# Delta attention on 32 by 32 tiles, with heads in row groups and state steps of 128x64

### What does this kernel compute?

```python
q = (x @ Wq).reshape(B, L, 8, 32); k = (x @ Wk).reshape(B, L, 8, 32)
k = k / max(norm(k), 1e-12); v = silu(x @ Wv); beta = sigmoid(x @ Wb)
def step(S, (qt, kt, vt, bt)):          # for each token; S is 32x32 for each head
    Sk = einsum('bhk,bhkv->bhv', kt, S)
    S = S + einsum('bh,bhk,bhv->bhkv', bt, kt, vt - Sk)
    ot = einsum('bhk,bhkv->bhv', qt, S)
return layernorm(o) * ln_w + ln_b
```

### What does the change do?

Keys, queries and values are projected transposed (channels on partitions, 128x512), so four heads lie in four groups of 32 partitions. VectorE turns blocks of 32x32 where TensorE transposed before, and the expanded copies KX and QX, the memsets of the solved tile and the mask over the state are gone. Every product of the delta attention after the projections becomes one 32x32x32 matmul for each head and chunk, on the diagonal tiles of the array (`lanes(r)` in, `lanes(r)` out). The state is 128x64 for all 8 heads, and both hops of a step are VectorE additions of 128x64. Beta is computed by 128 matmuls of two columns. The outputs come out transposed and are turned by TensorE (`turn_out`). The schedule is new: row 1's inversions stand after row 0's last `finish`, beside run 1 of the FFN. The core of the diff:

```diff
...
+    cross.0.7.0 +2 cross.0.7.1 +1 +6 ffn_out.0 norm_x2.1 apply.0.0 apply.0.1 key_state.0.0 project_in.1
+    update.0.0 outputs.0.0 key_state.0.1 project.1.0 update.0.1 outputs.0.1 key_state.0.2 keys_turn.1.0
+    update.0.2 outputs.0.2 key_state.0.3 keys_turn.1.1 update.0.3 outputs.0.3 turn_out.0.0 rates.1
+    finish.0.0.0 finish.0.0.1 finish.0.0.2 project.1.2 finish.0.0.3 finish.0.0.4 key_state.0.4 keys_sum.1.0
...
+    outputs.0.13 key_state.0.14 update.0.14 outputs.0.14 key_state.0.15 outputs.0.15 turn_out.0.3 finish.0.3.0
+    finish.0.3.1 finish.0.3.2 finish.0.3.3 finish.0.3.4 invert.1.1.0 invert.1.1.1 invert.1.2.0 invert.1.2.1
+    invert.1.3.0 invert.1.3.1 ffn_turn.1 route.1 rank_groups.1 +4 invert.1.4.0 invert.1.4.1 invert.1.5.0
+    invert.1.5.1 invert.1.6.0 invert.1.6.1 invert.1.7.0 invert.1.7.1 invert.1.8.0 invert.1.8.1 invert.1.9.0
+    invert.1.9.1 invert.1.10.0 invert.1.10.1 rank_experts.1 +4 invert.1.11.0 invert.1.11.1 invert.1.12.0
+    invert.1.12.1 invert.1.13.0 invert.1.13.1 weigh.1 parts.1 invert.1.14.0 +1 invert.1.14.1 +2 invert.1.15.0
...
+    finish.1.3.4 ffn_turn.2 route.2 rank_groups.2 rank_experts.2 ffn_out.1 +5 weigh.2 parts.2 +101 ffn_out.2
...
+                    def rates(row):
+                        pe.wait_ge(ld_delta, 3 * 16)
+                        pe.wait_ge(D[row]["xt"], 2)
+                        b = early(row).take(pe, ("b", row))
+                        for g in range(DG):
+                            for k in range(NH):
+                                for r in range(4):
+                                    last = pe.matmul(b[lanes(r), 2 * g:2 * g + 2], XT[:, k, tokens(g)],
+                                                     WB[:, k, 2 * r:2 * r + 2], start=k == 0, stop=k == NH - 1)
+                        last.then_inc(early(row).filled, 1)
+                    def pairs(row, a):
+                        pe.wait_ge(D[row]["kht"], a + 1)
+                        pe.wait_ge(D[row]["qc"], a + 1)
+                        for name, right in (("a", KHT), ("pt", QT[row])):
+                            b = early(row).take(pe, (name, row, a))
+                            for g in range(DG):
+                                for r in range(4):
+                                    last = pe.matmul(b[lanes(r), tokens(g)], KHT[lanes(r), a, tokens(g)],
+                                                     right[lanes(r), a, tokens(g)], start=True, stop=True)
+                            last.then_inc(early(row).filled, 1)
+                    def apply(row, a):
+                        pe.wait_ge(D[row]["tld"], 4 * 16)
+                        if row == 1 and a == 0:
+                            pe.wait_ge(D[0]["vn"], DG)
+                            pe.wait_ge(D[0]["s"], DG - 1)
+                            pe.wait_ge(D[0]["os"], NT)
+                        b = late.take(pe, ("w", row, a))
+                        pe.wait_ge(D[row]["kb"], a + 1)
+                        for g in range(DG):
+                            for r in range(4):
+                                last = pe.matmul(b[lanes(r), tokens(g)], KB[lanes(r), a, tokens(g)],
+                                                 TT[lanes(r), a, tokens(g)], start=True, stop=True)
+                        last.then_inc(late.filled, 1)
+                        b = late.take(pe, ("u", row, a))
+                        pe.wait_ge(D[row]["vb"], a + 1)
+                        for g in range(DG):
+                            for r in range(4):
+                                last = pe.matmul(b[lanes(r), tokens(g)], TT[lanes(r), a, tokens(g)],
+                                                 VB[lanes(r), a, tokens(g)], start=True, stop=True)
+                        last.then_inc(late.filled, 1)
+                    def key_state(row, g):
+                        if g == 0:
+                            return
+                        if g == 1:
+                            late.wait_empty(pe, ("u", row, NH - 1))
+                            pe.wait_ge(D[row]["wt"], NH)
+                        pe.wait_ge(D[row]["s"], g)
+                        for a in range(NH):
+                            for r in range(4):
+                                last = pe.matmul(CH[lanes(r), a * DN:a * DN + DN], WT[row][lanes(r), a, tokens(g)],
+                                                 S[lanes(r), g % 2, a, :], start=True, stop=True)
+                        last.then_inc(D[row]["ks"], 1)
+                    def update(row, g):
+                        if g == DG - 1:
+                            return
+                        if g == 0:
+                            late.wait_empty(pe, ("u", row, NH - 1))
+                        pe.wait_ge(D[row]["vn"], g + 1)
+                        for a in range(NH):
+                            for r in range(4):
+                                last = pe.matmul(CH[lanes(r), (2 + a) * DN:(3 + a) * DN], KP[row][lanes(r), a, tokens(g)],
+                                                 VN[lanes(r), g % 2, a, :], start=True, stop=True)
+                        last.then_inc(D[row]["up"], 1)
+                    def outputs(row, g):
+                        i, c = g // 4, g % 4
+                        bank = OB[i % 2]
+                        pe.wait_ge(D[row]["vn"], g + 1)
+                        if g == 0:
+                            late.wait_empty(pe, ("u", row, NH - 1))
+                        if c == 0 and i >= 2:
+                            pe.wait_ge(D[row]["os"], i - 1)
+                        for a in range(NH):
+                            at = slice(a * P + c * DQ, a * P + c * DQ + DQ)
+                            if g > 0:
+                                for r in range(4):
+                                    pe.matmul(bank[lanes(r), at], S[lanes(r), g % 2, a, :], QT[row][lanes(r), a, tokens(g)],
+                                              start=c == 0 and a == 0, stop=False, skip_group_check=True)
+                            for r in range(4):
+                                last = pe.matmul(bank[lanes(r), at], VN[lanes(r), g % 2, a, :], PT[row][lanes(r), a, tokens(g)],
+                                                 start=g == 0 and a == 0, stop=True, skip_group_check=True)
+                        if c == 3:
+                            last.then_inc(D[row]["o"], 1)
+                    def turn_out(row, i):
+                        pe.wait_ge(D[row]["ot"], i + 1)
+                        for a in range(NH):
+                            last = pe.transpose(OB[i % 2][:, C + a * P:C + a * P + P], OTS[:, a, :], ident[:, :])
+                        last.then_inc(D[row]["tr"], 1)
...
+                    def keys_turn(row, a):
+                        dve.wait_ge(D[row]["kc"], a + 1)
+                        dve.transpose(KP[row][:, a, :], KR[:, a, :]).then_inc(D[row]["kt"], 1)
+                    def keys_scale(row, a):
+                        dve.wait_ge(D[row]["rn"], a + 1)
+                        kp = by_chunk(KP[row][:, a, :])
+                        dve.tensor_tensor(kp, kp, SS[:, a, 1, :].unsqueeze(2).to_broadcast([P, DG, DN]), ALU.mult)\
+                           .then_inc(D[row]["kh"], 1)
+                        dve.wait_ge(D[row]["kh"], a + 1)
+                        dve.transpose(KHT[:, a, :], KP[row][:, a, :]).then_inc(D[row]["kht"], 1)
+                    def values_turn(row, a):
+                        if row == 1 and a == 0:
+                            late.wait_fill(dve, ("u", 0, NH - 1))
+                        dve.wait_ge(D[row]["vc"], a + 1)
+                        dve.transpose(VB[:, a, :], VR[:, a, :]).then_inc(D[row]["vt"], 1)
+                    def pairs(row, a):
+                        b = early(row).wait_fill(dve, ("a", row, a))
+                        dve.wait_ge(D[row]["be"], 1)
+                        if row == 1 and a == 0:
+                            dve.wait_ge(D[0]["st"], 8 * 16)
+                        dve.tensor_tensor(by_chunk(AS[:, a, :]), by_chunk(b[:, :]),
+                                          BT[row][:, :, a].unsqueeze(2).to_broadcast([P, DG, DQ]), ALU.mult)\
+                           .then_inc(D[row]["as"], 1)
+                        dve.wait_ge(D[row]["as"], a + 1)
+                        dve.sem_inc(early(row).empty(("a", row, a)), 1)
+                        b = early(row).wait_fill(dve, ("pt", row, a))
+                        dve.tensor_tensor(by_chunk(PT[row][:, a, :]), by_chunk(b[:, :]),
+                                          K32["causal"][:, :].unsqueeze(1).to_broadcast([P, DG, DQ]), ALU.mult)\
+                           .then_inc(D[row]["pt"], 1)
+                        dve.wait_ge(D[row]["pt"], a + 1)
+                        dve.sem_inc(early(row).empty(("pt", row, a)), 1)
+                    def apply(row, a):
+                        b = late.wait_fill(dve, ("u", row, a))
+                        dve.tensor_copy(UN[row][:, :, a, :], by_chunk(b[:, :])).then_inc(D[row]["un"], 1)
```

(149 more changed lines are left out.)

294 lines of the change are left out of this document (90 added, 204 removed).

### Where does the old version spend its time?

One profiled execution on the slowest core, in us unless ns is written; L12 is line 12 of the kernel. 1 busy time (PEld: TensorE's weight loads), 2 busy tenths in 40 slices (PEclk: granted clock), 3 DMA queues, 4 the chain that ended last, 5 costly groups with the idle time before them and its releaser, 6 DMA issues. The chain is left out here.

```text
span 741.3 us, 11858 instructions; the slowest of 8 cores (714.9 to 741.3 us)
## 1 busy us (share of the span) xinstructions
PE 668.2 (90%) x4689; PEld 415.4 (56%) x4689; DVE 457.2 (62%) x906; ACT 233.0 (31%) x463; POOL 228.9 (31%) x202
## 2 busy tenths in 40 slices
PE   6999787999999999987899979985689999989996
PEld 2484444575565555555665556764456666645664
DVE  3636878676876766666369943469753444783333
ACT  1323543125432222344433224510222222323332
POOL 1040977426133100027442325520011212222222
PEclk8876988676787788989999989998589999999999
DMA  8500030000030011030233120110212101103210
GB/s 240 186 0 1 1 127 1 2 1 0 1 89 15 15 42 57 15 86 14 84 93 65 35 57 2 23 37 1 50 17 83 39 31 44 29 29 102 71 58 29
DMA packets 35785, 34.73 MB, mean 47 GB/s; under 512 B 19601, under 2 KB 25810, under 8 KB 35218
## 3 DMA queue, kind: packets, MB, share of 16 engines
q1 hardware_dynamic: 35730, 33.98, 16.4%
HBM read 30.69 MB, written 3.28 MB: 46 GB/s over the span
## 5 line engine op out<-in xcount | busy, mean ns | idle before, releaser
L483 POOL TENSOR_TENSOR fb_hp<-fb_h,fb_hp 128x512 f16<-128x512 f32 x54 | 65.6, 1215 | 167.0 <-ACT fb_hp L472 167.0
L400 PE MATMUL bank<-WD,fb_hp 128*128 128x256 f16 x648 | 81.6, 275 | 7.2 <-POOL fb_hp L483 6.9
L570 DVE TENSOR_TENSOR fb_th<-fb_th,fb_spread 128x512 f32<-128x512 f32 x48 | 35.1, 732 | 75.7 <-ACT fb_th L464 61.5
L400 PEld LDWEIGHTS bank<-WD,fb_hp 128*128 128x128 f16 x648 | 61.8, 98 | 29.1 <-POOL fb_hp L483 12.7
L472 ACT CAST fb_hp<-fb_h 128x512 f16<-128x512 f32 x54 | 33.4, 618 | 88.2 <-DVE fb_h L579 88.0
L363 PE MATMUL bank<-fb_xt,WG 128*128 128x512 f16 x216 | 56.4, 395 | 0.6 <-DVE fb_xt L500 0.6
L464 ACT ACTIVATE fb_th<-bank,FS 128x512 f32<-128x512 f32 x54 | 37.1, 688 | 62.8 <-PE bank L363 62.7
L363 PE MATMUL bank<-fb_xt,WU 128*128 128x512 f16 x216 | 55.7, 391 | 0.3 <-DVE fb_h L579 0.3
L281 POOL TENSOR_TENSOR ve<-ve,consts 128x1 f32<-128x1 f32 (+1 forms) x20 | 16.4, 819 | 108.8 <-DVE ve L276 108.8
L579 DVE SCALAR_TENSOR_TENSOR fb_h<-bank,FU,fb_th 128x512 f32<-128x512 f32 x54 | 40.5, 751 | 13.9 <-PE bank L363 11.9
L363 PEld LDWEIGHTS bank<-fb_xt,WU 128*128 128x128 f16 x216 | 20.7, 101 | 26.5 <-issue 4.7
(11 more groups left out here) (321 smaller groups left out, 1381.6 us busy)
## 6 DMA issues: line engine op xcount, KB each, us to landing
fb_spread<-fb_weights SPq DMA_DIRECT2D x48, 256.0 KB, 3.3
up<-fa_weights SPq DMA_DIRECT2D x12, 256.0 KB, 3.3
gate_down<-in_gate SPq DMA_DIRECT2D x1, 2304.0 KB, 12.9
up<-in_up SPq DMA_DIRECT2D x1, 2304.0 KB, 19.3
gate_down<-in_down SPq DMA_DIRECT2D x1, 2304.0 KB, 8.8
X<-in_x SPq DMA_DIRECT2D x2, 512.0 KB, 13.4
WR<-in_w_rkvo SPq DMA_DIRECT2D x1, 1024.0 KB, 6.9
gate_down<-fa_weights SPq DMA_DIRECT2D x4, 256.0 KB, 3.5
```

Of the source, the lines that this page charges most:

```text
L400: last = pe.matmul((YA, YB)[t // 2][:, (t % 2) * C:(t % 2) * C + C], self.hp[:, e % 2, ph, t * P:t * P + P], WD[:, pw, e, :], start=e == 0 ...
L483: eng.tensor_tensor(self.hp[:, e % 2, 1, :], self.h[:, :], self.hp[:, e % 2, 0, :], ALU.subtract)\
L570: dve.tensor_tensor(th, th, self.spread[r % SLOTS], ALU.mult).then_inc(self.s["wd"], 1)
```

### How fast was the old version?

| | |
|---|---|
| time, median of 3 (lowest to highest) | 740.24 us (733.82 to 752.84) |
| profiled execution, span of the slowest core | 741.3 us (cores 714.9 to 741.3) |
| TensorE matmul busy | 668.2 us (90%), 4689 instructions |
| TensorE weight load busy | 415.4 us (56%) |
| VectorE busy | 457.2 us (62%) |
| ScalarE busy | 233.0 us (31%) |
| GpSimd busy | 228.9 us (31%) |
| TensorE, 500 to 550 us | 32.0 us busy of 50, granted clock 0.73 |

### What happened to the run time?

New time over old: 1.0917, so slower.

The changed kernel takes 803.76 us (median of 5 runs, 801.13 to 851.85) against 740.24 us before; the ratio is 1.0917, 95% interval 1.0801 to 1.1034: slower by 9%. Ratios leave out executions in which one die, four of the eight cores, ran longer at a lower clock, and medians do not; the profiled execution of the kernel before was such a one (cores 4 to 7 took 732.8 to 741.3 us, cores 0 to 3 took 714.9 to 726.3), with nearly all of the difference ahead of run 0's routing, so stages of the two kernels are compared from there on. The profiled execution of the changed kernel spans 799.7 us on its slowest core.

A forecast was written before the change was run, and what follows sets the result against it. The prediction took most of the second part as bound by TensorE, whose work would hardly fall; starvation, a dearer `apply` and shorter steps were summed to about +17 us, giving 757 us, range 718 to 788 us.

The forecast's parts named there:

- row 1's inversions starve TensorE: Behind row 0's last `finish`, 20 VectorE steps with only eight FFN items between them: TensorE starved some 20 us.
- the bare routing of run 2: Routing for the last FFN run, with no FFN item beside it: TensorE starved 8 us more.
- run 1 begins 3 us later: Start of the second FFN run: near 533 us instead of 530.
- the product with the inverses costs 10 us more: The wider `apply`, ahead of each chain of state steps: costs 10 us.
- The steps behind it: State steps after `apply`: shorter steps give back about 10 us for each row.
- a tiny matmul instruction takes 27 ns: Beta, `pairs`, `apply` and state steps: 27 ns per instruction, an estimate; about 73 us a row against about 70 before.
- Rival named in the forecast: Diagonal tiles overlap, TensorE sheds some 60 us over both rows, time near 720 us; faster by over 2% had 0.25.

The follow-up runs named there:

- run 0: Not a follow-up kernel: the first of the three FFN runs inside each kernel, a run being 18 experts, put at 70 us by the prediction; no time of its own given.

### Why was the prediction wrong?

The forecast was 757 us, slower, in a range of 718 to 788 us. The direction was right, and for the reason given, the order; the time was not: 803.76 us.

- **The main cause is the order of the steps, not the tiles.** With the new arithmetic in the order before, the kernel took 1.011 times the time before; with the old arithmetic in the new order, 1.086 times; with both new, 1.092 times.

The table shows where, in us, as the median of the eight cores (lowest to highest). The first column counts from run 0's first routing matmul to the start of row 0's product with the inverses, the second from there to run 1's first matmul, the third from there to the end.

| | front | row 0's steps | run 1 to the end |
|---|---|---|---|
| the kernel before | 113.4 (111.9 to 114.2) | 94.5 (93.5 to 96.5) | 208.7 (207.0 to 210.9) |
| the changed kernel | 123.7 (121.6 to 128.4) | 99.3 (98.4 to 100.9) | 256.5 (255.1 to 257.8) |
| new arithmetic, order before | 107.8 (106.9 to 108.9) | 113.0 (110.8 to 113.7) | 202.5 (201.7 to 205.2) |
| old arithmetic, new order | 125.6 (124.4 to 127.6) | 107.1 (106.4 to 109.1) | 249.2 (248.7 to 252.0) |
| new arithmetic, order before but for the last stage | 108.2 (107.0 to 111.0) | 101.4 (101.0 to 102.4) | 256.2 (253.1 to 257.2) |
| new arithmetic, order before but for run 2's bare routing | 108.5 (107.3 to 109.7) | 113.1 (111.4 to 114.3) | 211.7 (210.1 to 212.1) |

- **Forecast: row 1's inversions starve TensorE for some 20 us, and the bare routing of run 2 costs 8 us more. Right in kind, too small, and the step that failed most.** From run 1's first matmul to the end the time rose by 48 us, not 28. With the new arithmetic in the order before, putting back only this stage of the new order raised the ratio from 1.0111 to 1.0684, 5.7 points, some 42 us: about 34 us for the inversions beside run 1 and 8 to 9 us for the routing. So the routing was sized well and the starved stretch was not. The forecast counted VectorE's work between few FFN items, which is the wait of 14.3 us for the routing weights. It put at nothing that the FFN items give out before the inverses are done, so that the end of the last `cross` and the way through DRAM are waited for bare: 3.4 and 8.6 us.

- **Forecast: run 1 begins 3 us later. It began 15 us later.** From run 0's routing to run 1's first matmul the two stretches took 223.0 us against 207.9. With few FFN items ahead of them TensorE waited 8.9 us for run 0's routing weights, and with all of run 0 used up it waited 3.4 us for the first inverses. The front is the rest of the order's cost: it takes 123.7 us in the changed kernel and 108.2 with the new arithmetic in the order before but for the last stage, while the other two stretches of these kernels differ by some 2 us at most. By the ratios, 1.0917 against 1.0684, that is about 17 us.

- **The forecast's sum does not come out of its terms.** It named 3 us for the later start of run 1, 20 and 8 us for the starved stretch and the routing, and for row 1 a product 10 us dearer with steps 10 us cheaper. These give 31 us, not the 17 that it added up; with 31 the forecast would have been 771 us and still 33 us short.

- **Forecast: the product with the inverses costs 10 us more ahead of each chain of state steps. It cost 8.6 us more for row 0, near by luck.** It took 12.3 us after (442.5 to 454.9) and 3.7 us before (434.0 to 437.7). Of the 12.3 us, 5.2 are pauses that the forecast did not know of, and the matmuls themselves cost less than it thought. The steps behind it were to give back 10 us for each row; from the first state step of row 0 to run 1's first matmul it took 85.4 us (456.7 to 542.1) against 88.6 (441.8 to 530.4), only 3 us less, and that with the inversions gone from this stretch.

- **Forecast: a tiny matmul instruction takes 27 ns, so TensorE's work hardly falls. This is false.** In a long run it takes 9 ns: 128 begin in 1.18 us. For both rows beta, the pair products and the product with the inverses were busy 36 us, against 70 by the forecast. Only in the state steps the price came near, 50 us against 54, and for another reason: a group there has 16 instructions and takes 0.33 to 0.44 us, of which the last instruction alone is over 0.2. The price had been taken from matmuls with 128 moving columns on four column groups. The Trainium skill, page "TensorEngine Tiling (Array Packing)", section "Tiling Modes", under "Key Properties", says that different tiles can load weights and multiply in parallel. By that rule the trace agrees: 9 ns between starts, 212 ns for the mean of one. The wrong price did not turn the direction, because what the tiles saved was lost to waits, as the next point shows; that is luck.

- **Rival named in the forecast: a tiny instruction at half of 27 ns, and a time near 720 us. The price came true with room to spare in long runs, and the time did not.** With the new arithmetic in the order before, TensorE was busy for 36 us less from run 0's routing on (333 us against 369, medians of the cores) and the time stayed. Where that went shows in the stretch from the start of row 0's product with the inverses to run 1's first matmul (window, length, busy time of PE, its weight loads, VectorE, ScalarE and GpSimd with their counts, then the granted clock, the DMA share and GB/s), before:

```profile
434.00:530.40 96.40, 74.48 (x854) 55.47 (x855) 61.20 (x181) 28.21 (x83) 29.55 (x34) 0.87 0.06 12
```

The same stretch of the new arithmetic in the order before:

```profile
422.90:535.60 112.70, 60.96 (x2322) 44.15 (x2322) 60.25 (x187) 12.60 (x26) 15.39 (x15) 0.61 0.06 12
```

By the table the front became 5.6 us shorter, the last stretch 6.2 us shorter, and this one 18.5 us longer. In it TensorE works 13.5 us less (61.0 against 74.5) and idles 29.8 us more (51.7 against 21.9). Of PE's waits in it:

```profile
PE bank L1592 <- DVE d_s L1834: 11.0, 7, 2.8
PE bank L1604 <- DVE vn L1823: 8.9, 12, 2.8
...
PE bank L1592 <- issue: 4.3, 2, 2.5
PE bank L1556 <- issue: 3.8, 2, 2.4
```

The pauses with nothing to wait for ("issue") take 16.4 us in all, where there were none. The state steps' hops over VectorE leave their results in VN (`vn`) and in the state (`d_s`). The waits for VectorE take 31.7 us in all against 17.9; VectorE does the same inversions as before and now both hops of every step. The granted clock is lower, 0.61 against 0.87: of three groups of eight projection instructions two took 6.6 and 6.1 us and the third, at full clock, 3.7. So the gain of the tiles went into pauses and waits on VectorE, in about equal parts, in the one stretch that has no FFN to fill it; what the slower clock took beside them was not separated. That the time would come back without the pauses is not shown.

### What carries over to other kernels?

When a change brings new arithmetic and a new order, run each alone: the order is a text edit, and here it held nearly all of the loss. On engines that take their work in order, filler work must be kept for the places where a chain leaves through another engine or through DRAM; spread evenly, it is gone when the longest wait comes. A matmul price is to be read from matmuls of the same tile shape in a run of the same length. And 36 us less work on an engine busy 90% of the time bought no time here, since the stretch with no filler grew by more, in waits and pauses, than its work shrank.

### What did the runs show of the hardware?

Long runs of 32x32 matmuls pause with nothing to wait for. In the product with the inverses of row 0 TensorE resumes at 446.77 us, issues 128 matmul instructions, about 13 ns apart, and as many weight loads, 256 instructions, and stands still for 1.7 us until 450.38 us; so it goes on. In the second part of the kernel after these pauses sum to 25 us. The queue of instructions brought 60 packets and 0.98 MB after against 37 and 0.61 MB before, 16 KB each: 23 more for 5643 more instructions. The packets also come at the pauses. From 442 to 456 us the queue brought four:

```profile
q8 instruction: 4, 0.07, 1.8%
```

The first three lie near 444.5, 447.9 and 451.5 us, and TensorE resumes 2.2 to 2.6 us after each (446.77, 450.38 and 453.99). With a quarter of these matmuls in the same places there was no pause. That the pauses are the loading of instructions is inferred from these counts and times; no run changed the loading alone. The Trainium skill, page "Runtime: NRT & Kernel Launch", section "Instruction fetch mechanics", says that instructions come in blocks of 256 and that crossing into the next is mostly hidden. The spacing of the pauses agrees; the hiding does not for instructions this short, and there the measurement decides.

An instruction of a 32-bit matmul with 128 columns of weights over 32 moving columns took 112 ns, and four with 32 columns of weights on four diagonal tiles 36 ns together.
